# One program for the fourth attention layer and its experts: token normalising and routing placed inside the attention march

**Trace summary.** The page is one execution under the profiler, slowest core; times in us unless marked ns, Lnnn a source line. Parts: engine busy times, 40 slices in busy tenths (PEclk is TensorE's granted clock), DMA queues, the critical chain, the costliest instruction groups (busy, mean ns, idle before and its releaser), DMA issues. The chain is left out here.

```text
span 1727.6 us, 22490 instructions
## 1 busy us (share of the span) xinstructions
PE 1536.3 (89%) x6976; PEld 1061.8 (61%) x6976; DVE 921.8 (53%) x1997; ACT 730.0 (42%) x2045; POOL 515.8 (30%) x488
## 2 busy tenths in 40 slices
PE   3989998999977999998999999978556999979998
PEld 1667776777744555556788797744323666655554
DVE  7787889888744222223535445534674555533222
ACT  3878787888820111112344353332143555541110
POOL 3566578777620000002343342200001323320000
PEclk8999999999978999999999999986778999988999
DMA  4201000100053000001000000023110000000000
GB/s 177 105 4 56 4 4 28 48 1 1 1 226 132 0 0 1 0 1 56 1 1 1 1 16 11 0 92 122 48 50 1 1 1 1 1 2 1 0 0 25
DMA packets 8372, 52.75 MB, mean 31 GB/s; under 512 B 1717, under 2 KB 3781, under 8 KB 4928
## 3 DMA queue, kind: packets, MB, share of 16 engines
q1 hardware_dynamic: 7664, 50.50, 7.5%
q0 software_dynamic: 160, 0.68, 0.2%
q10 hardware_dynamic: 432, 0.15, 0.0%
HBM read 50.94 MB, written 1.05 MB: 30 GB/s over the span
## 5 line engine op out<-in xcount | busy, mean ns | idle before, releaser
L1147 DVE TENSOR_TENSOR l0f_hidden<-l0f_product,bank 128x512 f32<-128x512 f32 x48 | 33.0, 688 | 186.6 <-PE bank L1087 185.1
L1115 ACT ACTIVATE l0f_silu<-bank 128x512 f32<-128x512 f32 x48 | 28.7, 597 | 234.2 <-PE bank L1074 234.2
L823 POOL TENSOR_TENSOR l0a_stepped<-l0a_y,l0a_m 128x512 f32<-128x512 bf16 x64 | 76.1, 1190 | 108.0 <-DVE l0a_m L625 107.7
L845 POOL TENSOR_TENSOR l0a_head_rstd<-l0a_head_var,all_minus_half 128x4 f32<-128x4 f32 x96 | 100.6, 1051 | 12.8 <-DVE l0a_head_var L644 12.7
L1074 PE MATMUL bank<-l3f_xn_t,all_weights_b 128*128 128x512 f32 (+1 forms) x208 | 100.1, 627 | 2.9 <-DVE l3f_hidden L1147 2.9
L1074 PE MATMUL bank<-l0f_xn_t,all_weights_b 128*128 128x512 f32 x192 | 94.6, 616 | 0.9 <-DVE l0f_hidden L1147 0.9
L1097 PE MATMUL bank<-all_weights_a,l0f_hidden 128*128 128x256 f32 x384 | 91.6, 382 | 2.1 <-DVE all_x L1154 2.1
L776 ACT ACTIVATE l0a_work<-bank,l0a_neg_max 128x128 f32<-128x128 f32 x256 | 90.3, 369 | 5.7 <-DVE l0a_neg_max L657 5.6
L1074 PE MATMUL bank<-l0f_xn_t,all_weights_a 128*128 128x512 f32 x192 | 91.9, 601 | 0.0
L243 POOL TENSOR_TENSOR l1a_l1a_norm_rstd<-l1a_l1a_norm_var,all_minus_half 128x8 f32<-128x8 f32 x1 | 1.6, 1630 | 299.6 <-DVE l1a_l1a_norm_var L229 299.6
L1500 DVE TENSOR_TENSOR all_weights_a<-bank,all_cols 128x512 f32<-128x512 f32 x64 | 44.1, 691 | 85.8 <-PE bank L1357 85.7
(11 more groups left out here) (399 smaller groups left out, 3885.9 us busy)
## 6 DMA issues: line engine op xcount, KB each, us to landing
all_weights_a<-in_l_w_q SPq DMA_DIRECT2D x2, 2048.0 KB, 16.1
all_weights_b<-in_l_e_gate SPq DMA_DIRECT2D x1, 3072.0 KB, 10.3
all_weights_a<-in_l_e_up SPq DMA_DIRECT2D x1, 3072.0 KB, 13.1
all_weights_a<-in_l_e_down SPq DMA_DIRECT2D x1, 3072.0 KB, 20.1
all_weights_b<-in_l_w_qx SPq DMA_DIRECT2D x1, 2048.0 KB
all_weights_b<-in_l_w_proj_x SPq DMA_DIRECT2D x1, 2048.0 KB, 17.7
all_weights_b<-in_l_w_proj SPq DMA_DIRECT2D x1, 2048.0 KB, 9.0
all_weights_b<-in_l_w_q SPq DMA_DIRECT2D x1, 2048.0 KB
```

The lines of the kernel that those rows point to most:

```text
L823: done = g.tensor_tensor(stepped[:, 0:n], value, step, ALU.add)
L845: g.tensor_tensor(head_rstd[:, m % 2, :], head_var[:, m % 2, :], res.minus_half[:, 0:HU], ALU.pow)\
```

**Starting point.**

- time, median of 3 runs: 1735.34 us (1733.1 to 1735.41)
- the profiled execution: its time, its span: 1729.76 us, 1727.6 us
- busy: TensorE, VectorE, ScalarE, GpSimd: 89%, 53%, 42%, 30%
- granted TensorE clock, mean: 0.94
- last attention (l3a), from about 1310 us to: 1540.7 us
- first up product of the experts: 1558.62 us
- last down product ends, output written: 1721.3 us, 1727.6 us

**Reference program.**

```python
def _L3_xattn_ref(hidden_states, encoder_hidden_states, Wq, Wk, Wv, Wo, q_norm_w, k_norm_w):
    # 16 query heads, 4 key/value heads, head size 128
    q = rms_norm((hidden_states @ Wq).reshape(B, S, 16, 128), q_norm_w)
    ...
    scores = jnp.einsum('bqhd,bkhd->bhqk', q, k) * scale
    probs = jax.nn.softmax(scores, axis=-1)
    out = jnp.einsum('bhqk,bkhd->bqhd', probs, v)
    return out.reshape(B, S, N_HEADS * HEAD_DIM) @ Wo

def _L3_ffn_ref(x, gate_w, w1, w2, w3, sw1, sw2, sw3):
    # 8 routed experts of width 176 and a shared one, the two best of each token
    scores = jax.nn.softmax(xf @ gate_w.T, axis=-1)
    top_scores, top_idx = jax.lax.top_k(scores, 2)
    combine = zeros((T, 8)).at[arange(T)[:, None], top_idx].set(top_scores)
    for e in range(8):
        h = jax.nn.silu(xf @ w1[e]) * (xf @ w3[e])
        out = out + combine[:, e:e + 1] * (h @ w2[e])
    shared = jax.nn.silu(xf @ sw1) * (xf @ sw3) @ sw2
    return shared + out

x = x + _L3_xattn_ref(_layernorm(x), ctx_2048, ...)
x = x + _L3_ffn_ref(_layernorm(x), ...)
```

**Modification.** The two programs become one march without a barrier. Tile t is normalised for the experts (variance, rows, transposes, copy) two tiles after its attention began; the router's logits of the first four tiles are made and their experts picked while the last tiles are in the attention. The up products of chunk n stand in step 63 + n, so that the first ones fall beside the last steps of the attention; the downs stand seven steps behind the ups, with eight buffers for the hidden rows, and one bank instead of two takes the spread weights. The second half of the tokens is routed in steps 72 to 75, during the first half's chunks. The output is written in four transfers, each as soon as two tiles are done. The expert mathematics and the count of its products are the same.

Besides what is shown, the diff has the new buffers and semaphores, and `shift_logits` and `share_gates`, which do for four tiles what the expert program did for eight.

```diff
...
@@ -1739,13 +1739,28 @@
                                    (l3_key_rstd, L3_KEYS)])
 
 
-def layer3_attention(nc, top, res, w):
+def layer3(nc, top, res, w, out):
 
 
     EPS = 1e-6
     NA, STEPS = 4, 8
     UNIT = [0, 2, 4, 6]
     NORM = [5]
+    E, WIDTH, HALVES, HALF = 8, 176, 2, 4 * P
+    TOTAL, PARTS = (E + 1) * WIDTH, 3 * (E + 1)
+    CHUNKS = [(c, min(P, TOTAL - c)) for c in range(0, TOTAL, P)]
+    NCH = len(CHUNKS)
+    NF = HALVES * NCH
+    FIRST_UP = TILES * STEPS - 1
+    DOWN, DEEP = 7, 8
+    VTS = (FIRST_UP + NF + DOWN) // STEPS + 1
+    F_VAR = [(t + 2) * STEPS + 1 for t in range(TILES - 2)] + [65, 69]
+    F_ROWS = [(t + 2) * STEPS + 3 for t in range(TILES - 2)] + [66, 70]
+    F_TURN = [(t + 2) * STEPS + 4 for t in range(TILES - 2)] + [67, 71]
+    LOGITS = [F_TURN[4], 72]
+    SHIFT, SHARE, FIRST, SECOND, SPLIT = [53, 72], [54, 73], [55, 73], [56, 74], [57, 74]
+    TURN_WEIGHTS = [F_TURN[5], 75]
+    ADD = [FIRST_UP + (h + 1) * NCH - 1 + DOWN for h in range(HALVES)]
...
+        f_xn_t = mem.sb("f_xn_t", [KC, TILES * P])
+        f_rows = mem.sb("f_rows", [2, D])
+        f_moments = mem.sb("f_moments", [TILES, 2])
+        f_var = mem.sb("f_var", [2])
+        f_rstd = mem.sb("f_rstd", [2])
...
+        written = mem.sem("written")
 
...
         q_bank, turn_bank, score_bank = res.banks[0:2], res.banks[2], res.banks[3:5]
         probs_bank, mix_bank, out_bank = res.banks[5], res.banks[6], res.banks[7]
         w_q, w_o = res.place["l3_w_q"], res.place["l3_w_o"]
+        w_gate, w_up, w_down, w_route = (res.place["l3_" + k] for k in ("e_gate", "e_up", "e_down", "route"))
+        gate_banks, up_banks, spread_bank, late_bank, down_banks = \
+            res.banks[0:2], res.banks[2:4], res.banks[4], res.banks[5], res.banks[6:8]
+
+        hidden = [view(res.wa, start + i * HALF, HALF) for start in (16384, 22528) for i in range(DEEP // 2)]
+
+        def f_bank(t):
+            return turn_bank if t < TILES - 2 else late_bank
+
+        def gate_bank(h):
+            return turn_bank if h == 0 else late_bank
+
+        def chunk_at(b, k):
+            n = b * STEPS + k - FIRST_UP
+            return n if 0 <= n < NF else None
+
+        def attention(function):
+            def of_tile(b, k):
+                if b < TILES:
+                    function(b, k)
+            return of_tile
+
+        def once(steps, function):
+            def at_step(b, k):
+                if b * STEPS + k in steps:
+                    function(steps.index(b * STEPS + k))
+            return at_step
+
+        every = range(STEPS)
         block = mem.ctx.enter_context(nc.Block())
+
+        @block.sync
+        def _(sp):
+            for h in range(HALVES):
+                for k in range(2):
+                    f_x_done.wait(sp, f_x_done.at(h, k + 1))
+                    tiles = slice(4 * h + 2 * k, 4 * h + 2 * k + 2)
+                    sp.dma_start(out[:, tiles, :], res.x[:, tiles, :]).then_inc(written, 16)
+            sp.wait_ge(written, 16 * 2 * HALVES)
 
...
                     xn_ready.wait(pe, xn_ready.at(b, 1))
                 if a == 3:
                     xn_ready.wait(pe, xn_ready.at(min(b + 1, TILES - 1), 1))
+                if a == 2 and 2 <= b:
+                    f_xn_ready.wait(pe, f_xn_ready.at(b - 2, 1))
...
                                    start=(a == 0 and h == 0), stop=(a == NA - 1 and h == HU - 1))
                 mm.then_inc(projected_out.sem, 1)
 
+            def f_turn_rows(t):
+                f_rows_ready.wait(pe, f_rows_ready.at(t, 1))
+                if t < TILES - 2:
+                    q_kept.wait(pe, q_kept.at(t + 2, 2))
+                elif t == TILES - 2:
+                    probs_t_ready.wait(pe, probs_t_ready.at(TILES - 1, NA))
+                else:
+                    f_xn_ready.wait(pe, f_xn_ready.at(t - 1, 1))
+                for c in range(KC):
+                    mm = pe.transpose(f_bank(t)[:, c * P:(c + 1) * P], f_rows[:, t % 2, c * P:(c + 1) * P], res.ident[:])
+                mm.then_inc(f_rows_turned.sem, 1)
+
+            def gate_logits(h):
+                f_xn_ready.wait(pe, f_xn_ready.at(4 * h + 3, 1))
+                if h == 0:
+                    pe.wait_ge(res.loaded["l3_route"], 16)
+                for t in range(4):
+                    for c in range(KC):
+                        mm = pe.matmul(gate_bank(h)[:, D + t * E:D + (t + 1) * E], f_xn_t[:, c, (4 * h + t) * P:(4 * h + t + 1) * P],
+                                       w_route[:, c, :], start=(c == 0), stop=(c == KC - 1))
+                mm.then_inc(logits_made.sem, 1)
+
+            def turn_weights(h):
+                weight_ready.wait(pe, weight_ready.at(h, 1))
+                for t in range(4):
+                    mm = pe.transpose(gate_bank(h)[:, D:BANK].bitcast(BF16)[0:PARTS, t * P:(t + 1) * P],
+                                      weight_parts[:, t, :, :].rearrange("p a e -> p (a e)"), res.ident16[:])
+                mm.then_inc(weight_turned.sem, 1)
+
+            def up_products(b, k):
+                n = chunk_at(b, k)
+                if n is None:
+                    return
+                h, j = divmod(n, NCH)
+                col, m = CHUNKS[j]
+                if n == 0:
+                    for name in ("gate", "up"):
+                        pe.wait_ge(res.loaded["l3_e_" + name], 16)
+                    rows_kept.wait(pe, rows_kept.at(TILES - 1, NA - 1))
+                if n == 1:
+                    rows_kept.wait(pe, rows_kept.at(TILES - 1, NA))
+                if j == 0:
+                    f_xn_ready.wait(pe, f_xn_ready.at(4 * h + 3, 1))
+                silu_done.wait(pe, silu_done.at(n - 2, 1))
+                hidden_done.wait(pe, hidden_done.at(n - 2, 1))
+                for bank, weights in ((gate_banks[n % 2], w_gate), (up_banks[n % 2], w_up)):
+                    if weights is w_up and n == 0:
+                        q_kept.wait(pe, q_kept.at(TILES - 1, NA))
+                    if weights is w_up and n == 1:
+                        exp_done.wait(pe, exp_done.at(TILES - 1, NA - 1))
+                    for c in range(KC):
+                        mm = pe.matmul(bank[0:m, :], weights[:, c, col:col + m], f_xn_t[:, c, h * HALF:(h + 1) * HALF],
+                                       start=(c == 0), stop=(c == KC - 1))
+                mm.then_inc(up_made.sem, 1)
+
+            def spread_weights(b, k):
+                n = chunk_at(b, k)
+                if n is None:
+                    return
+                h, j = divmod(n, NCH)
+                col, m = CHUNKS[j]
+                if n == 0:
+                    pe.wait_ge(select_in, 16)
+                    exp_done.wait(pe, exp_done.at(TILES - 1, NA))
+                if j == 0:
+                    weight_t_ready.wait(pe, weight_t_ready.at(h, 1))
+                hidden_done.wait(pe, hidden_done.at(n - 1, 1))
+                pe.matmul(spread_bank[0:m, :], select[0:PARTS, col:col + m], weight_t[0:PARTS, h * HALF:(h + 1) * HALF],
+                          start=True, stop=True).then_inc(spread.sem, 1)
+
+            def down_products(b, k):
+                n = chunk_at(b, k)
+                if n is None:
+                    return
+                h, j = divmod(n, NCH)
+                m = CHUNKS[j][1]
+                hidden_done.wait(pe, hidden_done.at(n, 1))
+                if n == 0:
+                    pe.wait_ge(res.loaded["l3_e_down"], 16)
+                    mixed_t_ready.wait(pe, mixed_t_ready.at(TILES - 1, NA))
+                    x_done.wait(pe, x_done.at(TILES - 1, 1))
+                if j == 0:
+                    f_x_done.wait(pe, f_x_done.at(h, 0))
+                for t in range(4):
+                    mm = pe.matmul(down_banks[t // 2][:, (t % 2) * D:(t % 2 + 1) * D], hidden[n % DEEP][0:m, t * P:(t + 1) * P],
+                                   w_down[0:m, j, :], start=(j == 0 and t % 2 == 0), stop=(j == NCH - 1),
+                                   skip_group_check=True)
+                mm.then_inc(down_made.sem, 1)
+
             turn_rows(-1, 0)
-            march(TILES, STEPS, [(score, later(UNIT, 2)), (turn_probs, later(UNIT, 4)), (turn, later(UNIT, 1)),
-                                 (mix, later(UNIT, 5)), (project, UNIT), (turn_rows, NORM),
-                                 (project_out, later(UNIT, 6))])
+            march(VTS, STEPS, [(attention(score), later(UNIT, 2)), (attention(turn_probs), later(UNIT, 4)),
+                               (attention(turn), later(UNIT, 1)), (attention(mix), later(UNIT, 5)),
+                               (attention(project), UNIT), (once(F_TURN, f_turn_rows), every),
+                               (once(LOGITS, gate_logits), every), (once(TURN_WEIGHTS, turn_weights), every),
+                               (attention(turn_rows), NORM), (attention(project_out), later(UNIT, 6)),
+                               (up_products, every), (spread_weights, later(every, 1)),
```

(180 more changed lines are left out.)

**Outcome.** The kernel now needs 1.5% less time.

The changed kernel takes 1706.8 us (median of four runs, 1703.83 to 1707.29), the kernel before 1734.22 us beside it. The ratio is 0.9848, 95% interval 0.9816 to 0.9881: 1.5% or 26 us faster. The profiled execution has a span of 1705.3 us.

A forecast was written before the change was run, and what follows sets the result against it. TensorE was taken to bound both programs; gains of about 31 us (passage, experts, run-out, output) less costs in the march gave a net 24 us, so 1711 us was predicted, range 1703 to 1721.

The forecast's parts named there:

- the small products that moved into the march: Transposes and logits from between the programs, moved into the march where TensorE stays busy: cost 5.7 us at full clock.
- the passage between the programs: From the attention's last product to the first up product: 17.9 us go, 5.7 us are paid, 12 us gained.
- the experts' slow start and half-way stop: Experts, first up to last down: 15 us beyond the chunks (low clock, routing-weight wait, stop between halves), all should go.
- A step with a wrong reason: Experts' halves: downs seven steps late and early second-half routing remove the stop, part of the 15 us.
- one whose size holds: End of the attention: its run-out idle time, about 1 to 2 us, is filled with up products.
- The cost that missed: In the march, query transposes wait for the new ScalarE copy behind its exponentials: some 0.7 us a tile, six tiles.
- The choice of experts, the table reloads and the rest of the routing: Small VectorE routing operations and ScalarE table reloads as Exp and Silu alternate: some 3 us more cost.
- the 7 us of costs forecast: In the march: query-transpose waits of 0.7 us a tile for six tiles, plus 3 us of routing operations and table reloads.
- The end: Output behind the last addition: 5.6 us before, about 3 for a quarter of it, so 2.5 us gained.
- The rival: March steps stretched over 3 us a tile and experts' interleaved start stalling on shared banks: 1742 us; chance of slower 0.03.

**Why the prediction was right, and which of its terms were not.**

**The cause.** The kernel went from 1734.2 to 1706.8 us because TensorE, the bound of both programs, nearly always has products at hand where it used to stand before a chain of small operations (last addition to x, normalising, transposes, logits, choice, weights), and because nothing stops it at the half any more. With only the position of the first up product moved, directly behind the attention, the kernel took 1717.5 us; moved further, behind all routing, 1730.1 us (ratio to the old kernel 0.9987, 0.9971 to 1.0002). The second move opens the routing chain, with 9.9 us of waits and a granted clock down to 0.50 ahead of the first up product, and adds 1.5 us of waits in the steps without downs: 12.7 us together, close to half of the gain. That 1730.1 us is the old time again does not mean that the rest of the change is worth nothing: this variant also has 5.2 us of waits in the steps that hold ups and no downs, where the changed kernel has 1.7, and a variant with the downs two steps behind and all routing ahead of the ups was not run.

**What the gain is made of.** Laid side by side from the attention's first projection to the end, the two traces differ by 25.6 us. Gone are the passage of 17.9 us between the attention's last product and the first up product, the 15.0 us that the old experts took beyond 26 chunks of 5.68 us, 1.9 us of waits in the attention's run-out and 1.5 us at the output, 36.3 us together. Of the 15.0 us, 7.7 are the old stop at the half, where from 1630.05 to 1660.41 us four chunks took 30.4 us instead of 22.7. Against the 36.3 us stand 5.7 us of new waits, told below, and the small products that moved into the march; by the difference these cost some 5 us, and the prediction had booked 5.7.

The prediction booked the passage between the programs as 12 us and the experts' slow start and half-way stop as 15 us. The low clock was in both sums, and it was about half of them. Up to the last down product the time fell from 410.1 to 386.0 us with the same 1472 TensorE instructions, and of these 24.1 us 16.2 are busy time. Some 12 of the 16.2 can be named in rows that ran at a granted clock of 0.50 to 0.86: the logits (6.99 us, now 3.7), the transposes (4.4, now 3.1), the ups of the first three chunks (15.4, now 10.9), and a set of ups and one of downs at the half (5.37 and 3.54, now 3.60 and 1.99). In the old passage and directly behind it slow products cost 9.1 us and waits 8.4 us. The old kernel with 16 useless products in its idle time shows the price of the clock directly: 1724.8 us, ratio 0.9961 (0.9941 to 0.9981), with the 32 products of the logits in 3.98 us instead of 6.99.

In the old passage the granted clock fell to 0.50 within the 5.6 us of idle time ahead of the transposes; in the new experts' stretch TensorE idled for 1.8 of 161.4 us, and it was 1.00 throughout. The Trainium skill, "TensorE: Matmul & The Clock Gate", Part 1, says of the clock that "the default state is throttled, and activity releases the throttle"; these two rows agree. But the old kernel with 48 useless products there kept 1.00 until 1558.6 us and then had a mean of 0.61 for 10 us in which TensorE was busy 92% of the time. The fall came during the logits, products with only 8 output columns, and in the variants with the first up product behind all routing and with 16 useless products it began during them too. In the changed kernel the same products ran at 1.00. No run varied them, so why the clock fell there stays open.

**A step with a wrong reason, and one whose size holds.** The prediction credited the downs standing seven steps behind the ups with removing the stop between the halves; the stop went, but not for that. With the first up behind the attention and the downs two steps behind, as in the old kernel, TensorE was busy for 35.0 of 35.0 us around the half and the kernel took 1708.6 us. At the old stop there were three waits of 0.94, 0.94 and 2.07 us (on hidden rows and on the addition to x), and products at a low clock behind them. What of the new order removed it was not taken apart further. And the prediction filled the attention's run-out with ups as a gain of 1 to 2 us: the variant with both choices undone is 2.2 us slower in the traces, from the attention's first projection to the end. That fits this size, but the run times of the two kernels do not tell them apart. The depth of seven is what it takes to start the ups early, while the attention still holds the banks of the downs; without that overlap it costs: with seven and no overlap the kernel took 1717.5 us. In steps without downs the ups wait up to 0.87 us each for the hidden rows of the chunk two before, whose banks they need.

**The cost that missed.** The prediction put 0.7 us a tile, 4.2 us in all, on the query transposes waiting for the copy of the experts' rows behind ScalarE's exponentials. No such wait is in the trace: the attention's output product of 1.9 us stands between the row transposes and the query transposes and covers the copy. This term was wrong, and its place in the sum was taken by others that the prediction had too small or not at all. VectorE's routing operations stand in its order ahead of the copy of the queries, and the scores waited 1.15 and 2.50 us on TensorE for that copy; a third wait of 0.33 us for it has no routing operation ahead of the copy, as VectorE had idled for ScalarE's squares. Without the choice of experts the wait of 2.50 us was gone and the time from the attention's first projection to the end was 2.1 us shorter. The choice of experts, the table reloads and the rest of the routing had been given 3 us together and came to 3.7 in those two waits alone; the reloads of 1.28 us (three between 1539 and 1549 us) left TensorE no idle time. The two waits of 0.87 us for hidden rows stood in no term. So the 7 us of costs forecast and the 5.7 us of waits measured (4.0 for the copied queries, 1.7 for hidden rows) are near each other in part by luck: one term of 4.2 us did not come at all.

**The end.** Four transfers instead of one: 2.5 us were forecast and 1.5 measured (6.3 to 4.8 us behind the last product). The forecast took 5.6 us for the old output, counted from the end of the first of the two last additions to x; behind the second the output took 5.0 us, and in the changed kernel 3.5 us where 3 were forecast. From the issue of the last transfer, 256 KB, to the end of the program it is 3.5 us where the one transfer of 1024 KB took 4.2 us: a quarter of the bytes but not a quarter of the time.

**The rival.** The way to a slower kernel was a march stretched by over 3 us a tile and experts' first chunks that stall on shared banks. Neither came: up to the last projection the march grew by 6.8 us over eight tiles, moved products included, and from the first up product at 1539.1 us TensorE had no idle time until 1571 us.

**What to carry to other kernels.**

Where a TensorE-bound stage follows another through a chain of small dependent operations, put that chain for the early tiles inside the first stage and let the next stage's products start before the chain of the last tiles: exposing that chain again cost close to half of the 1.5% gained here, with no barrier put back and the downs as many steps behind as before. Price such a gap twice, once as idle time and once as the slow products behind it, which here cost at least as much. Then look at each engine's order of work: small operations put in ahead of a copy that TensorE waits for hold TensorE up too: the choice of experts for the first half, some 4 us on VectorE, made it wait 2.5 us here.

**What the runs showed of the hardware that was not expected.**

A small VectorE operation took five times as long as its like where GpSimd worked beside it. In the changed kernel (both engines in order of time):

```profile
1509.11 1.04 POOL L2311 TENSOR_TENSOR l3a_probs<-l3a_probs,l3a_row_inv 128x512 f32<-128x512 f32 x1 [0.52 <-DVE l3a_row_inv L2117]
1509.18 1.02 DVE L2141 TENSOR_TENSOR l3a_gate_work<-l3a_shares,l3a_gate_row 128x32 f32<-128x32 f32 x1
...
1510.27 0.19 DVE L2143 TENSOR_TENSOR l3a_gate_work<-l3a_gate_work,all_rank 128x32 f32<-128x32 f32 x1
```

The comparison of 128x32 elements takes 1.02 us and ends at 1510.20, just behind GpSimd's scaling, which ends at 1510.15; the next operation of the same size takes 0.19 us. The same holds for the normalised rows of 128x256 in the changed kernel: the attention's, which start 0.08 us after GpSimd's scaling in the place looked at (1492.89 us), take 1.12 us, the experts', right behind them, 0.40 us. The Trainium skill, "SBUF — State Buffer", describes a pair of SBUF ports shared by VectorE and GpSimd as a lock held for the whole instruction, so that the loser waits; the first pair of rows agrees, and no run here took it apart.
